# First channel attention: row maximum with the band added, on three of eight head pairs

**Profiler page.** The page is one execution under the profiler, slowest core; times in us unless marked ns, Lnnn a source line. Parts: engine busy times, 40 slices in busy tenths (PEclk is TensorE's granted clock), DMA queues, the critical chain, the costliest instruction groups (busy, mean ns, idle before and its releaser), DMA issues. The chain is left out here.

```text
span 3663.1 us, 95956 instructions
## 1 busy us (share of the span) xinstructions
PE 3303.8 (90%) x37316; PEld 2289.7 (63%) x37316; DVE 2355.9 (64%) x4366; ACT 1943.0 (53%) x5229; POOL 2081.7 (57%) x3086
## 2 busy tenths in 40 slices
PE   9999699886999999999999999999987887588885
PEld 6777466564677777777777777777753444354554
DVE  5555367344788788878788787877766665343433
ACT  1111255323676766777766777667754555244444
POOL 2333588533566666666666666666553555455553
PEclk9999799897999999999999999999997989799998
DMA  2000554002111111111111112111105543555545
GB/s 82 12 12 9 135 130 104 26 1 50 45 55 47 53 50 50 50 47 53 56 44 50 47 52 59 41 50 48 44 24 111 144 125 101 168 169 171 173 135 218
DMA packets 223129, 278.60 MB, mean 76 GB/s; under 512 B 58548, under 2 KB 186872, under 8 KB 216280
## 3 DMA queue, kind: packets, MB, share of 16 engines
q1 hardware_dynamic: 203340, 237.24, 23.0%
q0 software_dynamic: 18432, 34.96, 2.8%
q10 hardware_dynamic: 908, 0.27, 0.1%
HBM read 162.13 MB, written 125.83 MB: 79 GB/s over the span
## 5 line engine op out<-in xcount | busy, mean ns | idle before, releaser
L2215 PE MATMUL head_ring<-gd_xT,head_w 128*128 128x512 f32 x1024 | 508.3, 619 | 8.7 <-DMA head_w<-gd_w 5.4
L1547 POOL DMA_INDIRECT ytok<-exp_arena,exp_cur x256 | 249.2, 974 | 201.8 <-ACT exp_arena L1448 130.1
L2543 DVE TENSOR_TENSOR head_Xs<-head_bx,head_join 128x512 bf16<-128x512 f32 x320 | 219.9, 687 | 81.7 <-PE head_bx L2257 81.7
L2215 PEld LDWEIGHTS head_ring<-gd_xT,head_w 128*128 128x128 f32 x1024 | 175.4, 191 | 147.9 <-issue 135.1
L2508 DVE SCALAR_TENSOR_TENSOR head_cb_V<-head_ring,head_taps,head_cb_V 128x504 f32<-128x504 f32 (+2 forms) x384 | 263.1, 727 | 2.8 <-ACT head_cb_V L2370 2.8
L2340 PE MATMUL head_by<-head_wo,head_ogT 128*128 128x256 f32 x1016 | 253.1, 392 | 7.2 <-ACT head_ogT L2450 0.4
L2224 PE MATMUL head_ring<-head_w,gd_xT 128*128 128x256 f32 x1024 | 257.5, 395 | 0.0
L1111 DVE TENSOR_REDUCE cf_top<-cf_near 128x4 f32<-128x1024 f32 x128 | 155.2, 1219 | 95.2 <-PE cf_near L945 65.1
L1036 ACT ACTIVATE cf_prob<-cf_score 128x512 f32<-128x512 f32 x256 | 147.0, 604 | 127.2 <-PE cf_score L959 79.8
L2340 PEld LDWEIGHTS head_by<-head_wo,head_ogT 128*128 128x128 f32 x1016 | 182.5, 189 | 37.2 <-DVE rows_xc L2576 13.7
L2224 PEld LDWEIGHTS head_ring<-head_w,gd_xT 128*128 128x128 f32 x1024 | 185.4, 191 | 32.3 <-issue 0.3
(11 more groups left out here) (366 smaller groups left out, 9390.1 us busy)
## 6 DMA issues: line engine op xcount, KB each, us to landing
xbuf<-head_blank SPq DMA_DIRECT2D x64, 552.0 KB
exp_arena<-xbuf SPq DMA_DIRECT2D x64, 552.0 KB
head_gi<-scan SPq DMA_DIRECT2D x64, 256.0 KB
ytok<-head_blank SPq DMA_DIRECT2D x64, 256.0 KB
exp_arena<-ytok SPq DMA_DIRECT2D x14, 1024.0 KB, 11.6
moe_w<-moe_w SPq DMA_DIRECT2D x32, 384.0 KB
cb_Q<-qd SPq DMA_DIRECT2D x45, 192.0 KB
cb_K<-kd SPq DMA_DIRECT2D x45, 192.0 KB
```

The costliest lines, as they stand in the source:

```text
L1547: pool.indirect_dma_start(ytok, bass.IndirectOffsetOnAxis(ap=cur[i % AHEAD][s][:, b:b + 1], axis=0), y[i % RESULTS][s][:, b, :], None, bou ...
L2215: last = pe.matmul(b[:, :], w[:, c, FEAT[what]], xT[:, c, n % UNITS * N:n % UNITS * N + N], start=c == 0, stop=c == DC - 1)
L2543: dve.tensor_tensor((Ti if a == 0 else Xs)[:, :, :], bx[:, :].rearrange("p (q i) -> p q i", i=SEQ), join[:, a, :].unsqueeze(1).broadcast_t ...
```

**Old kernel.**

| | before |
|---|---|
| median time, us | 3651.93 |
| profiled execution, time / span, us | 3664.8 / 3663.1 |
| mean granted TensorE clock | 0.953 |
| TensorE busy, us (share) | 3303.8 (90%) |
| VectorE busy | 2355.9 (64%) |
| ScalarE busy | 1943.0 (53%) |
| GpSimd busy | 2081.7 (57%) |
| first to last start of a near matmul, us | 399.9 to 650.7 |

**Reference program.**

```python
q, k, v = jnp.split(x @ w_in.T + b_in, 3, axis=-1)      # x is mask transposed: n, t = 256, e = 64
scores = jnp.einsum('bqhd,bkhd->bhqk', q, k) / jnp.sqrt(jnp.asarray(d, q.dtype))
band = jnp.abs(idx[:, None] - idx[None, :]) <= local_size   # 64
scores = jnp.where(band[None, None], scores, neg)
attn = jax.nn.softmax(scores, axis=-1)
o = jnp.einsum('bhqk,bkhd->bqhd', attn, v).reshape(n, t, e) @ w_out.T + b_out
y = jax.nn.relu(jnp.transpose(o, (0, 2, 1))) * encodings
out = jnp.einsum('nit,io->not', y, w_ct) + b_ct[None, :, None]
```

**Patch.** Head pairs 1, 4 and 6 of each tile have no band matmul; for them VectorE runs four operations that add the band in float32, write back in place and leave the negated maximum. The first bf16 part is cast by ScalarE; the last part is written by the second subtraction, and the same for the parts of the maximum. The multiplication with the values comes one unit later, and the plan's later steps move.

```diff
-    SLOTS, RING, GROUP, LAG, FIRSTS, BEHIND = 4, 12, 4, 32, 4, 6
+    SLOTS, RING, GROUP, LAG, FIRSTS, BEHIND = 4, 12, 4, 32, 4, 7
+    SUMMED = (1, 4, 6)
-    plan = {"prepare": -36, "split0": -35, "split1": -33, "split2": -31, "split3": -29, "split4": -27, "spread": -28, "gather": -17, "values": -2, "fetch": -8, "tops": 17, "turn": 21,
-            "place": 22, "unload": 53, "sort": 55, "invert": 56, "ratio": 58, "wo": 63, "ct": 66, "close": 67, "store": 70}
+    plan = {"prepare": -36, "cast": -35, "split0": -34, "split1": -32, "split2": -30, "spread": -28, "gather": -17, "values": -2, "fetch": -8, "tops": 17,
+            "turn": 22, "place": 23, "unload": 54, "sort": 56, "invert": 57, "ratio": 58, "wo": 65, "ct": 68, "close": 69, "store": 72}
...
-                        pe.matmul(b[:, 0:QB * KW], ident16[:, :], band16[:, :], start=True, stop=False, skip_group_check=True)
+                        plain = n % H // 2 in SUMMED
+                        if not plain:
+                            pe.matmul(b[:, 0:QB * KW], ident16[:, :], band16[:, :], start=True, stop=False, skip_group_check=True)
                         for i in range(QB):
                             last = pe.matmul(b[:, i * KW:i * KW + KW], Q[s][0:NEAR, j, i * P:i * P + P],
-                                             K[s][0:NEAR, j, FIRST[i]:FIRST[i] + KW], start=False, stop=True, skip_group_check=True)
+                                             K[s][0:NEAR, j, FIRST[i]:FIRST[i] + KW], start=plain, stop=True, skip_group_check=True)
...
+                    elif what == "cast":
+                        act.wait_ge(qk_ready, since(n + 1))
+                        if n >= 2:
+                            act.wait_ge(spread_in[n % 2], (n - 2) // 2 * WRITES + WRITES)
+                        act.copy(part[n % 2][:, 0, :, :], qk[n % 2][:, :, :]).then_inc(cast_ready, 1)
...
+                        if j // 2 in SUMMED:
+                            for a in range(2):
+                                for i in range(QB):
+                                    held = near[n // 2 % 2][:, a * 512 + i * KW:a * 512 + i * KW + KW]
+                                    last = dve.tensor_tensor_reduce(out=held, in0=held, in1=band[:, i * KW:i * KW + KW], scale=-1.0, scalar=3e38,
+                                                                    op0=ALU.add, op1=ALU.min, accum_out=top[t % 2][:, i, j + a:j + a + 1])
+                            last.then_inc(top_ready, 1)
+                        else:
+                            dve.tensor_reduce(...)
...
-                        if step % 2 == 0:
-                            pool.tensor_copy(part[u][:, i, :, :], left[:, :, :]).then_inc(split_step, 1)
+                            pool.wait_ge(cast_ready, since(n + 1))
+                            pool.tensor_tensor(rest[u][:, :, :], qk[u][:, :, :], part[u][:, 0, :, :], ALU.subtract).then_inc(split_step, 1)
+                        elif step == 1:
+                            pool.tensor_copy(part[u][:, 1, :, :], rest[u][:, :, :]).then_inc(split_step, 1)
                         else:
-                            pool.tensor_tensor(rest[u][:, :, :], left[:, :, :], part[u][:, i, :, :], ALU.subtract).then_inc(split_step, 1)
+                            pool.tensor_tensor(part[u][:, 2, :, :], rest[u][:, :, :], part[u][:, 1, :, :], ALU.subtract).then_inc(split_step, 1)
```

More of the change, by code:

```diff
@@ L457, in stage_banded @@
         top_in, next_in = m.sems("top_in", SLOTS), m.sem("next_in")
-        qk_filled, qk_ready, split_step = m.sem("qk_filled"), m.sem("qk_ready"), m.sem("split_step")
+        qk_filled, qk_ready, cast_ready, split_step = m.sem("qk_filled"), m.sem("qk_ready"), m.sem("cast_ready"), m.sem("split_step")
         v_filled, v_ready = m.sem("v_filled"), m.sem("v_ready")
@@ L465, in stage_banded @@
         ln = [NormSems(m, u) for u in range(2)]
-        SPLITS = 2 * PARTS - 1
+        SPLITS, TOPS = 3, 4
         WRITES, READS = (PARTS + PARTS + 2) * 16, 2 * PARTS * 16
@@ L499, in _ @@
                         for i in range(PARTS):
-                            sp.wait_ge(split_step, t * SPLITS + min(2 * i + 1, SPLITS))
+                            if i:
+                                sp.wait_ge(split_step, t * SPLITS + i + 1)
+                            else:
+                                sp.wait_ge(cast_ready, t + 1)
                             for half, scratch, rows in ((0, qd, (i,)), (1, kd, (i, i + PARTS) if i + 1 < PARTS else (i,))):
@@ L558, in _ @@
                         b = near[n // 2 % 2][:, n % 2 * 512:n % 2 * 512 + 512]
-                        pe.matmul(b[:, 0:QB * KW], ident16[:, :], band16[:, :], start=True, stop=False, skip_group_check=True)
+                        plain = n % H // 2 in SUMMED
+                        if not plain:
+                            pe.matmul(b[:, 0:QB * KW], ident16[:, :], band16[:, :], start=True, stop=False, skip_group_check=True)
                         for i in range(QB):
                             last = pe.matmul(b[:, i * KW:i * KW + KW], Q[s][0:NEAR, j, i * P:i * P + P],
-                                             K[s][0:NEAR, j, FIRST[i]:FIRST[i] + KW], start=False, stop=True, skip_group_check=True)
+                                             K[s][0:NEAR, j, FIRST[i]:FIRST[i] + KW], start=plain, stop=True, skip_group_check=True)
                         last.then_inc(near_filled, 1)
                     elif what == "turn":
-                        pe.wait_ge(topsplit_step, n * SPLITS + SPLITS)
+                        pe.wait_ge(topsplit_step, n * TOPS + TOPS)
                         if held:
@@ L669, in _ @@
                         dve.wait_ge(near_filled, since(n + 1))
[L670 to L675, removed]
+                        if since((t - 1) * TOPS) > 0:
+                            dve.wait_ge(topsplit_step, since((t - 1) * TOPS))
+                        if j // 2 in SUMMED:
[5 more added lines that the diff above has]
+                            last.then_inc(top_ready, 1)
+                        else:
+                            dve.tensor_reduce(top[t % 2][:, :, j:j + 2].rearrange("p i j -> p j i"),
+                                              near[n // 2 % 2][:, :].rearrange("p (a k) -> p a k", a=2)[:, :, 0:QB * KW]
+                                              .rearrange("p a (i k) -> p a i k", i=QB),
+                                              AX.X, ALU.max, negate=True).then_inc(top_ready, 1)
                     elif what == "values":
@@ L729, in _ @@
                     elif what.startswith("split"):
[L730 to L733, removed]
+                        step = int(what[5:])
+                        if n * SPLITS + step > 0:
+                            pool.wait_ge(split_step, n * SPLITS + step)
                         if step == 0:
-                            pool.wait_ge(qk_ready, since(n + 1))
-                            if n >= 2:
-                                pool.wait_ge(spread_in[u], (n - 2) // 2 * WRITES + WRITES)
-                        if step % 2 == 0:
-                            pool.tensor_copy(part[u][:, i, :, :], left[:, :, :]).then_inc(split_step, 1)
+                            pool.wait_ge(cast_ready, since(n + 1))
+                            pool.tensor_tensor(rest[u][:, :, :], qk[u][:, :, :], part[u][:, 0, :, :], ALU.subtract).then_inc(split_step, 1)
+                        elif step == 1:
+                            pool.tensor_copy(part[u][:, 1, :, :], rest[u][:, :, :]).then_inc(split_step, 1)
                         else:
-                            pool.tensor_tensor(rest[u][:, :, :], left[:, :, :], part[u][:, i, :, :], ALU.subtract).then_inc(split_step, 1)
+                            pool.tensor_tensor(part[u][:, 2, :, :], rest[u][:, :, :], part[u][:, 1, :, :], ALU.subtract).then_inc(split_step, 1)
                         if (n, step) == (0, SPLITS - 1):
@@ L751, in _ @@
                             pool.wait_ge(topT_filled, since(n - 1))
[L752 to L760, removed]
+                        if n:
+                            pool.wait_ge(topsplit_step, n * TOPS)
+                        pool.tensor_copy(toppart[u][:, :, 0, :], top[u][:, :, :]).then_inc(topsplit_step, 1)
+                        pool.wait_ge(topsplit_step, n * TOPS + 1)
+                        pool.tensor_tensor(toprest[u][:, :, :], top[u][:, :, :], toppart[u][:, :, 0, :], ALU.subtract).then_inc(topsplit_step, 1)
+                        pool.wait_ge(topsplit_step, n * TOPS + 2)
+                        pool.tensor_copy(toppart[u][:, :, 1, :], toprest[u][:, :, :]).then_inc(topsplit_step, 1)
+                        pool.wait_ge(topsplit_step, n * TOPS + 3)
+                        pool.tensor_tensor(toppart[u][:, :, 2, :], toprest[u][:, :, :], toppart[u][:, :, 1, :], ALU.subtract).then_inc(topsplit_step, 1)
                     elif what == "wo":
```

**Effect.** Run time went up by 0.51%.

| | before | after |
|---|---|---|
| median time, us | 3665.13 (22 runs, 3638.64 to 3690.98) | 3680.67 (22 runs, 3670.04 to 3705.57) |
| ratio after / before | | 1.0051, 95% interval 1.0031 to 1.0071 |
| profiled execution, time / span, us | 3664.8 / 3663.1 | 3688.12 / 3686.4 |
| score matmuls, first to last start | 434.0 to 673.0: 239.0 us | 433.3 to 701.1: 267.8 us |
| one tile in the steady stretch at full clock | 16.36 us | 17.56 us |

The kernel became 0.5% slower, about 15 us. (The 3651.93 us that stand ahead of the prediction are the median of three of the runs before; with all 22 it is 3665.13.) In the two traces the whole loss is in the stage that was changed: its score matmuls take 28.8 us longer, while from the last of them to the end the program takes 2985 us after against 2990 before.

What follows compares the result with a forecast made beforehand. TensorE's own work was taken to bound the near stage. From 3651.93 us, band matmuls give at most 15.4 us, 4 are taken back for VectorE waits, leaving about 11 us less: 3641 us, range 3631 to 3656.

Steps and rivals of the forecast that it cites:

- TensorE's own work sets the pace: Steady stretch of the near stage, 400 to 651 us: TensorE, busy 95.9 of 100 us, was taken to bound it.
- GpSimd stays behind TensorE: Steady tile: GpSimd, nearest second at 87.2 of 100 us, loses two 0.61 us casts, about 1.2 of its 13 us.
- VectorE's price: Changed pairs: four operations of 0.36 us, 1.42 us a pair, replace one 0.95 us reduction; 1.4 us more per tile, 23 in all.
- The few microseconds that were taken back for bursts between the reciprocals: VectorE runs in order with two 0.95 us reciprocals between pairs and two near buffers; 4 us of gain allowed for waits.
- The band matmul's 0.16 us: Each band matmul removed, in 6 of 16 units, frees TensorE for 0.16 us; 96 units give at most 15.4 us.
- The shorter fill: In the fill, the operation behind the last split is shorter, saving under 1 us.
- The opposite case: VectorE's bursts end last in each tile, its 23 us uncovered by TensorE's 15: 8 us slower, 3660 us; slower had chance 0.06.
- harder case: VectorE's bursts end last and one of its four operations takes 0.45 us: 3675 us.

**Why the prediction was wrong.**

The forecast was 3641 us, 11 us below the kernel before, in a range of 3631 to 3656; the measured time is 3680.67 us against 3665.13, 0.51% slower by the measured ratio. Of the 40 us between forecast and measured time, some 13 are the base, three runs of the kernel before with a median of 3651.93; the other 27 are a gain of 11 us forecast and a loss of 15.5 measured.

**The main cause** is the plan, not the operations that were exchanged: in the steady stretch a tile takes 17.56 us instead of 16.36, and with the moved steps put back 16.33. Steps that come once a tile were moved by one or two of the 16 units, and two chains that pass through other engines lost their room: TensorE waits 1.4 us per tile ahead of the w_ct matmul for the gated tile (the relu's output times the encodings), which GpSimd now makes behind its work on the maxima in the same unit, and up to 1.3 us ahead of the next projection, until VectorE has read the one PSUM tile that both use. With all moved steps put back (the multiplication with the values and nine steps of the plan), and nothing else, the time was 3658.57 us, level with before (ratio 0.9987, interval 0.9957 to 1.0017). With the band matmul and the one reduction back in all pairs and the moved steps kept, a tile took 17.61 us and the time was 1.0089 of before. With GpSimd's multiplication for the gated tile put ahead of its work on the maxima within the unit, and nothing else changed, the tile was 16.59 us, which is 0.97 of the 1.2 us, and the time level with before (1.0003). The sums have a part in the second wait: without them it was 0.7 us, with them 1.25. Which of the moved steps make that wait was not taken apart.

**The step that failed first**: the prediction summed the operations and put the moved steps at nothing, though the diff has them in two lines; they cost 1.23 us per tile (17.56 against 16.33), 20 us in 16. What was to be done: for each moved step, take what its engine has ahead of it in the same unit, and how long TensorE takes to the unit where it needs the result.

**"TensorE's own work sets the pace"** failed as well. It was read from 95.9 us of busy time in 100. With 0.96 us of TensorE's work per tile gone and the plan as before, the tile took 16.33 us against 16.36. Its waits for the other engines had been short only because it came late to them: that for GpSimd's masks grew from 0.44 to 0.78 us per tile, and one of 0.43 for VectorE's o came up. The Trainium skill (Perfetto Trace Analysis, Identifying the Most-Contended Engine) holds the busy share of matmuls to be no good measure of how close TensorE is to its roofline, and goes by the matmul work done and by the busy share of weight loads instead. The trace agrees in so far as weight loads are busy for 66 us in 100 where the matmuls show 95.9.

**"GpSimd stays behind TensorE"** was argued from its sum, 13 us of work in a tile, less the two casts. The tile was taken as about 15 us where the trace has 16.36, so that 87.2 us in 100 are 14.3 us a tile. With the moved steps put back, GpSimd was busy for 79.1 us in 100, 12.9 us in a tile of 16.33, and VectorE for 76.6, 12.5 us where 11.8 were forecast. In total it did stay behind, but its order counts. GpSimd does splits, maxima and norm in one burst ahead of the masks. With the moved steps put back and one 1.15 us subtraction moved out of that burst, TensorE's wait for the masks fell to 0.19 us and the tile from 16.33 to 15.75 us.

**VectorE's price** was about right: four operations on 192 columns were estimated at 1.42 us a pair, and start 0.31 us apart, so that a pair takes 1.23 us up to the next operation and 1.37 to the last accumulator's end, against 0.95 for one reduction. The few microseconds that were taken back for bursts between the reciprocals were too few: once the wait for the masks was shortened, the four operations in place of one reduction cost 0.49 us per tile (15.75 against 15.26 us), some 8 us over 16 tiles, where 4 were allowed.

**The band matmul's 0.16 us** was right as a share of TensorE: with the moved steps put back, GpSimd's subtraction moved and one reduction per pair, which leaves the wait for o at 0.2 us and none for the masks, a tile is 1.10 us shorter than before, for 0.96 of matmuls. The Trainium skill (TensorE: Matmul & The Clock Gate, the section Wait — 56ns, not 53.3ns?) puts back-to-back matmuls N / 2.4 GHz + 2.5 ns apart, an estimate of 162.5 ns at 384 columns; the trace agrees, with 0.16 to 0.17 us.

**The shorter fill**, for which the forecast had under 1 us, gave 0.1 us: from the first scaled q to the first near matmul it is 12.9 us before (387.1 to 400.0) and 12.8 after (385.2 to 398.0).

**The opposite case** of the forecast had VectorE's bursts ending last, at 3660 us. The time did end on that side, but by the order of the steps; a kernel with no sum on VectorE showed the whole loss, 17.61 us a tile. (Its harder case, 0.45 us for one operation, comes to 3677 us by the same sum, not 3675: 48 pairs times 0.85 us, less 15.4.)

**The clock** was not in the forecast. In the trace the stretch of score matmuls is 28.8 us longer, 6 of them in the first tile, where TensorE ran at the lower level up to 445 us instead of about 430 (1 of the 6 is the later step of the values), and about 4 in five later tiles of 18.2 to 19.0 us. What made it rise later in that execution is not settled, and the moved steps do not decide it. In the run with two GpSimd steps exchanged, whose fill is the same program, the granted clock was 0.50 from 425 to 430 us and 1.00 from 430 to 435; in the kernel before with the band sum alone, whose plan is the old one, it stayed at 0.50 up to 445.

The stretch by itself lost 28.8 us and the median only 15.5. The stages behind the change took 5 us less after in this pair of traces, those ahead of it 0.7 less, and the traced execution of the changed kernel was 7.4 us above its median, while that of the kernel before was at its own. The runs of one kernel differ by 36 us (after) to 52 us (before), so a single trace does not give the loss of the median; the 1.2 us per tile, 19 us in 16, are its steady part.

**What to carry to other kernels.**

When the engines run one common timeline in program order, a step's unit is part of its cost: before moving one, write down for each result that another engine waits for how many units lie between, and what the producing engine has ahead of it in its program. A busy share of 96% does not show that an engine sets the pace; look at the waits that would grow if it came earlier. Here 0.96 us of work taken off TensorE was worth 0.03 us a tile, until those waits were shortened too. If one PSUM tile serves several steps in turn, the next step's write waits until the last step's result has been read. The Trainium skill (Perfetto Trace Analysis, Optimization Strategy) says that the same gap coming back again and again can mean too few buffers; here the gap ahead of the projection, 1.25 us, came back seven times in 480 to 600 us, once a tile. Whether a second PSUM tile would close it was not tried, and is not shown.

**What the runs showed of the hardware.**

A VectorE operation that adds two tiles and leaves a minimum appears as two records, one of 0.40 us over 192 columns and one of 0.14 us that reads the accumulator. They overlap with the next: the busy time of a pair (four such operations) is 2.1 us by the sum of its records, but the operations start 0.31 us apart. The timeline of the kernel after:

```profile
577.92 0.40 DVE L687 CUSTOM_DVE_ANT_0 cb_near<-cb_near,cb_band 128x192 f32<-128x192 f32 x1
578.23 0.14 DVE L687 DVE_READ_ACCUMULATOR2_ANT cb_top<- 128x1 f32 x1
578.23 0.40 DVE L687 CUSTOM_DVE_ANT_0 cb_near<-cb_near,cb_band 128x192 f32<-128x192 f32 x1
```

TensorE's granted clock stayed at the lower level through 425 to 445 us of the changed kernel although its records show it busy for 19.5 of those 20 us, while the kernel before had 0.93 there with 18.3 us busy; from 395 to 425 us, TensorE had waited three times for the first tile's data in both, 10.7 us in all before and 11.3 after.
